# Flamingo-style block on eight cores: picked heads' bias rows by GpSimd gather, context value products in four-head steps, spline and packed weights issued later

## The chip, the cores and the metric

One Trainium2 chip, all 8 cores. Each core runs the same program on its own batch entry (256 rows of 256 values), with the same weights. Everything is fp32. The time is the device time of the slowest core, in microseconds.

## The reference, cut to what matters

Four residual stages follow one another: (a) a masked cross attention to the context, (b) a gated expert layer with 4 experts, (c) an eight-head attention to the context followed by a KAN layer (a base product and spline products), (d) self-attention with a mixture of heads (each row picks 2 of 8) and then (f) a mixture of 16 experts. The parts that the change touches:

```python
# stage c: eight heads of 32 columns; probabilities times values
out = jnp.einsum('bhqk,bhkd->bqhd', attn, vh)            # -> layernorm -> kan_linear
# kan_linear: base = silu(x) @ base_w.T ; plus splines(x) @ (spline_w * scaler).T

# stage d: two picked heads of eight
gates = _topk_gates(x @ gate_w, 2)
q = (jnp.einsum('bsd,edh->bseh', x, q_w) + q_b) * HD ** (-0.5)
...                                                       # scores, relative bias, softmax, context
out = jnp.einsum('bqeh,ehd,bqe->bqd', ctx, o_w, gates)
return out + jnp.einsum('bqe,ed->bqd', gates, o_b)
```

`q_b` (8 x 128) and `o_b` (8 x 256) are the two head biases: a row needs only the two rows of each that belong to its picked heads.

## The kernel before

The 256 rows are two tiles of 128 (`t` = 0 and 1, written `/0` and `/1` in step names). The order of the work is written out by hand: `ORDER` lists for each engine the steps it runs, in program order; a step `name:arg/tile` calls the function of that name in the engine's part. Engines meet through semaphores alone (`Signal` counts them). Each engine is in order: a step that waits holds up all steps behind it on its engine.

Steps that the change and the prediction speak of:

- **SyncE (SP)** issues the loads from one queue: the opening weights, four expert units (`load_unit(0..3)`, 1 MB each in two transfers), then `wq`, the spline scaler, two spline groups, the two head biases (`BQ`, `BO`) and the packed remainder `load_packed("base")`. The last is one transfer of 2711.5 KB that holds the KAN base weights and all of stage d's weights. Units 4 to 7 follow; unit `u` waits until the slot's earlier user, `down:(u-4)` of both tiles, is through.
- **ScalarE (ACT)** runs `up:e/t` (the expert layer's ReLU, L956), `c_scores:j/t` (exp, L978), `c_probs`, and one step `halve_base` (L997), which waits for the packed remainder and halves the base weights. It stands in `ORDER` between `c_scores:1/0` and `c_scores:2/0`, and `up:3/1` comes after.
- **TensorE (PE)** runs `up`, `down:e/t` (hidden columns times the expert's second matrix, 128x256 products), `c_probs:j/t` (transposes of two heads' probabilities), `c_values:j/t` (value products of two heads, 32 output columns each; four such steps a tile), then `kan_mm`, and stage d: `d_one_hot/t` transposes the one-hot of the picked heads, `d_picked/t` adds `BQ` times that one-hot to the picked queries while turning them into columns, `d_columns/t` transposes the head gates, and `d_sum:0/t` begins with gates times `BO`. Steps named `..._idle` are unread products that keep the engine at work.
- **VectorE (DVE)** finds the best two heads (`d_best`), builds one-hots, picks the queries (`d_pick`, eight predicated copies a tile, L1392), and adds up the results (`d_out`, `ff_stats`, `ff_norm`).
- **GpSimd (POOL)** takes powers for the norms and, in `f_fetch`, gathers the picked experts' bias rows with an indirect DMA (L516).

A matmul of fp32 operands shows as two records in the trace. Bank and buffer rules: `c_probs:j` with j >= 2 reuses the buffer that the value products of step j-2 read.

Of the kernel before, what the change touches and what calls it, by code (L numbers as in the profile page):

```python
# [9 lines left out]
U32 = mybir.dt.uint32  # L10
# [59 lines left out]
def places(*sizes):  # L70
    at, table = 0, {}
    for name, n in sizes:
# [29 lines left out]
        c_probs:1/0 c_scores:3/0 c_residual/0 c_probs:2/0 c_values:0/0 c_values:1/0 c_turn/1 c_probs:3/0 c_query/1  # L102
        c_values:2/0 c_values:3/0 c_result/0 c_scores:0/1 c_scores:1/1 c_probs:0/1 kan_turn/0 c_scores:2/1
        c_probs:1/1 c_scores:3/1 c_residual/1 c_values:0/1 c_values:1/1 c_probs:2/1 kan_base/0 c_probs:3/1
        c_values:2/1 c_values:3/1 kan_mm:0/0 c_result/1 kan_mm_lower:0/0 kan_mm:1/0 kan_mm_lower:1/0 kan_turn/1
        kan_idle:0/0 kan_idle:0/1 kan_idle:1/0 d_turn/0 kan_base/1 d_values_gate/0 d_keys/0 d_query:0/0
        d_query:1/0 kan_mm:0/1 kan_mm_lower:0/1 kan_mm:1/1 kan_mm_lower:1/1 d_one_hot/0 d_picked/0 kan_idle:1/1
        d_turn/1 d_rel:0/0 d_rel:1/0 d_values_gate/1 d_query:0/1 d_keys/1 d_query:1/1 d_one_hot/1 d_scores/0
        scores_idle:0/0 d_columns/0 d_picked/1 d_probs:0/0 d_probs:1/0 d_values:0/0 d_rel:0/1 d_rel:1/1
        d_values:1/0 d_columns/1 d_scores/1 heads_idle:0/0 d_heads:0/0 d_heads:1/0 d_sum:0/0 d_sum:1/0 d_probs:0/1  # L110
# [40 lines left out]
        kan_power/1 src_power/0 src_power/1 d_fill/0 d_fill/1 ff_power/0 f_fetch/0 ff_power/1 f_fetch/1  # L151
# [37 lines left out]
def build_program(nc, x_in, ctx_t, mask, opening, packed, rows, bias_q, bias_e, bias_o, bias_f, spline_w, spline_s,  # L189
                  units, out):  # L190
    with ExitStack() as ctx:
# [19 lines left out]
        NPAD = HD + 2 * 256 + T * (P + RANKS * P)  # L211
        PAD = sb("zero_padded", [P, NPAD])
        BQ, BE, BO = PAD[:, 0:HD], PAD[:, 128:384], PAD[:, 384:640]
        gT = [PAD[:, 640 + t * P:640 + (t + 1) * P] for t in range(T)]
        OHT = [PAD[:, 896 + t * 256:896 + (t + 1) * 256] for t in range(T)]
# [59 lines left out]
        LG = each("logits", [P, EF])  # L275
        picks, picked_rows = each("picked_experts", [P, 2], U32), each("picked_bias_rows", [P, 2 * 256])
# [250 lines left out]
        def _(pe):  # L527
# [154 lines left out]
            def c_probs(t, j):  # L682
# [882 lines left out]
```

## Time and profile before

| | us |
|---|---|
| median of 3 runs | 162.57 (162.36 to 162.95) |
| the profiled execution's own time | 162.11 |
| its span, slowest core (core 3) | 160.4 |
| spans of the eight cores | 159.1 to 160.4 |
| PE busy in the span | 149.3 (93%) |
| DVE, ACT, POOL busy | 104.7, 64.4, 15.6 |

The span is the time from the first to the last instruction of a core; about 1.7 us lie around it. A row of the timeline gives start, duration, engine and line, operation, output and inputs, number of merged instructions, and in brackets how long the engine was idle before it and what ended that. "PE psum L529" is any plain matmul, since one helper line issues them all.

### The profile page before, as it was taken

The numbers are of one execution on the slowest core, as the hardware profiler recorded it, in microseconds if no ns is written. First come the engines' busy times: TensorE is split into PE (matmuls) and PEld (weight loads), VectorE is DVE, ScalarE is ACT, GpSimd is POOL, SyncE is SP. The second block draws the span as 40 slices with busy tenths as digits, with TensorE's granted clock in tenths as the row PEclk, the third lists the DMA queues.
The fourth block names the chain that finished last, engine by engine and source line by source line (L and its number), as shares of the span: only waits on it lengthen the run. The fifth ranks groups of instructions, "written<-read, shape, count | busy, mean of one in ns | idle before, by whom it ended". The sixth has DMA issues, their size and how long they took to land.

```text
span 160.4 us, 2637 instructions; the slowest of 8 cores (159.1 to 160.4 us)
## 1 busy us (share of the span) xinstructions
PE 149.3 (93%) x884; PEld 122.6 (76%) x884; DVE 104.7 (65%) x326; ACT 64.4 (40%) x205; POOL 15.6 (10%) x28
## 2 busy tenths in 40 slices
PE   6989999999999988789999998999979999999991
PEld 6658899979978853457876786578858989998880
DVE  0073575126948596898779986778354585768994
ACT  3015133953555353895048003147136250482020
POOL 8120110001000010100110001000001051310000
PEclk9999999999999999999999999999999999999999
DMA  4999999999580599300000000111200011020001
GB/s 113 242 295 294 215 298 358 335 343 331 223 267 3 137 274 254 124 0 0 6 0 0 0 0 0 67 39 64 46 3 0 6 33 33 0 69 0 0 0 65
DMA packets 6436, 18.19 MB, mean 113 GB/s; under 512 B 772, under 2 KB 2968, under 8 KB 6040
## 3 DMA queue, kind: packets, MB, share of 16 engines
q1 hardware_dynamic: 5512, 16.73, 34.9%
q10 hardware_dynamic: 720, 0.79, 1.7%
q0 software_dynamic: 192, 0.52, 1.1%
q8 instruction: 7, 0.11, 0.3%
q14 instruction: 5, 0.04, 0.1%
HBM read 17.25 MB, written 0.79 MB: 112 GB/s over the span
## 4 chain that ended last, share of the span: by engine, by line
PE 77%; DMA 7%; ACT 6%; DVE 4%; issue 2%; ACTq 1%; DVEq 0%; SPq 0%; POOL 0%
PE psum L529 72%; DMA x_loaded<-in_x_in 4%; DMA room_late_tile<-rel_rows 2%; PE psum L554 2%; DMA rel_rows<-room_late_tile 2%; PE psum L689 1%; ACT room_late_tile L1048 1%; ACT room_probs_tile L978 1%; DVE probs_columns_tile L1293 1%; ACT room_late_tile L1011 1%; PE psum L788 1%; ACT probs_columns_tile L986 1%; ACT room_late_tile L1060 1%; PE psum L807 1%; ACTq L1074 1%
## 5 line engine op out<-in xcount | busy, mean ns | idle before, releaser
L529 PE MATMUL psum<-normed_columns_tile,w_slot 128*128 128x128 f32 x256 | 30.9, 276 | 0.0
L529 PEld LDWEIGHTS psum<-normed_columns_tile,w_slot 128*128 128x128 f32 x256 | 30.2, 192 | 0.8 <-issue 0.5
L529 PE MATMUL psum<-w_slot,hidden_columns_tile 128*128 128x256 f32 x128 | 29.7, 381 | 0.3 <-issue 0.2
L529 PEld LDWEIGHTS psum<-w_slot,hidden_columns_tile 128*128 128x128 f32 x128 | 23.4, 190 | 4.4 <-issue 1.7
L956 ACT ACTIVATE hidden_columns_tile<-psum,packed_weights 128x128 f32<-128x128 f32 x64 | 17.9, 378 | 12.7 <-PE psum L529 12.6
L500 POOL TENSOR_TENSOR rstd_tile<-rstd_tile,minus_half 128x1 f32<-128x1 f32 (+1 forms) x12 | 6.9, 577 | 98.5 <-DVE rstd_tile L1115 98.5
L1458 DVE SCALAR_TENSOR_TENSOR residual_rows_tile<-psum,gates_tile,residual_rows_tile 128x256 f32<-128x256 f32 x30 | 13.8, 481 | 2.5 <-PE psum L529 1.8
L529 PE MATMUL psum<-spline_weights,room_late_tile 128*128 128x256 f32 x64 | 14.4, 381 | 0.0
L529 PEld LDWEIGHTS psum<-spline_weights,room_late_tile 128*128 128x128 f32 x64 | 12.0, 190 | 2.2 <-issue 0.6
L529 PE MATMUL psum<-packed_weights,normed_columns_tile 128*128 128x512 f32 (+3 forms) x40 | 10.8, 398 | 0.1
L978 ACT ACTIVATE room_probs_tile<-psum,neg_max_tile 128x256 f32<-128x256 f32 x16 | 7.4, 470 | 5.8 <-DVE neg_max_tile L1286 5.8
L529 PE MATMUL psum<-packed_weights,room_late_tile 128*128 128x256 f32 (+1 forms) x40 | 9.3, 378 | 0.0
L1277 DVE SCALAR_TENSOR_TENSOR x_tile<-psum,gates_tile,x_tile 128x256 f32<-128x256 f32 x8 | 3.8, 478 | 7.6 <-PE psum L529 7.6
L529 PEld LDWEIGHTS psum<-packed_weights,normed_columns_tile 128*128 128x128 f32 x40 | 6.1, 190 | 3.0 <-issue 2.4
L529 PEld LDWEIGHTS psum<-packed_weights,room_late_tile 128*128 128x128 f32 x40 | 7.4, 190 | 1.0
L529 PE MATMUL psum<-ctx_columns,ident 128*128 128x256 f32 x32 | 8.0, 383 | 0.0
L529 PE MATMUL psum<-c_head_keys,query_columns_tile 128*128 128x512 f32 x16 | 7.9, 593 | 0.0
L1392 DVE COPY_PREDICATED room_late_tile<-one_hot_tile,psum 128x256 f32<-128x256 int32 x16 | 7.1, 443 | 0.9
L1286 DVE TENSOR_REDUCE neg_max_tile<-psum 128x2 f32<-128x512 f32 x8 | 5.5, 686 | 3.2 <-PE psum L529 3.2
L689 PEld LDWEIGHTS psum<-ident,room_probs_tile 128*128 128x128 f32 x32 | 3.6, 140 | 4.7 <-ACT room_probs_tile L978 4.2
L689 PE MATMUL psum<-ident,room_probs_tile 128*128 128x128 f32 x32 | 5.0, 279 | 2.2 <-ACT room_probs_tile L978 1.8
L529 PEld LDWEIGHTS psum<-ctx_columns,ident 128*128 128x128 f32 x32 | 5.8, 190 | 0.8 <-ACT probs_columns_tile L1053 0.2
(181 smaller groups left out, 224.2 us busy)
## 6 DMA issues: line engine op xcount, KB each, us to landing
w_slot<-in_units SPq DMA_DIRECT2D x16, 512.0 KB, 11.2
packed_weights<-in_packed SPq DMA_DIRECT2D x1, 2711.5 KB, 26.0
spline_weights<-in_spline_w SPq DMA_DIRECT2D x2, 1024.0 KB, 22.6
first_weights<-in_opening SPq DMA_DIRECT2D x6, 128.0 KB, 5.7
packed_weights<-in_packed SPq DMA_DIRECT2D x1, 512.0 KB, 8.7
rel_rows<-room_late_tile SPq DMA_DIRECT2D x2, 256.0 KB, 2.3
bias_rows<-in_rows SPq DMA_DIRECT2D x1, 328.5 KB, 8.2
ctx_columns<-in_ctx_t ACTq DMA_DIRECT2D x2, 128.0 KB, 3.7
```

Source lines behind the costliest of these rows:

```text
L500: nc.gpsimd.tensor_tensor(rstd[t][:, 0:n], rstd[t][:, 0:n], minus_half[:, 0:n], ALU.pow).then_inc(rstd_ready.sem, 1)
L529: return pe.matmul(o, a, b, start=start, stop=stop)
L554: last = pe.transpose(o, XN[t][:, c * P:(c + 1) * P], ident[:, :])
L689: last = pe.transpose(PS[t][:, 2, a:a + P], PC[t][j % 2][:, h, c * P:(c + 1) * P], ident[:, :])
L788: last = pe.transpose(PS[t][:, 1 + r, c * P:(c + 1) * P], BS[t][:, r, c * P:(c + 1) * P], ident[:, :])
L807: last = pe.transpose(PS[t][:, 1 + half, h * P:(h + 1) * P], EX[t][:, half * EH + h, :], ident[:, :])
L956: last = nc.scalar.activation(HID[t][n % 2][:, h, :], hidden(t, n)[:, h, :], ACT.Relu, bias=bias[:, h:h + 1])
L978: last = nc.scalar.activation(PC[t][j % 2][:, h, :], halves(t, j % 2)[:, h, :], ACT.Exp, bias=nmax[t][:, k:k + 1], accum_out=sums[t][:, k: ...
L1277: v.scalar_tensor_tensor(X[t][:, :], PS[t][:, 2 + e % 2, 0:256], gates[t][:, e:e + 1], X[t][:, :], ALU.mult, ALU.add).then_inc(down_added. ...
L1286: v.tensor_reduce(nmax[t][:, j * HEADS:(j + 1) * HEADS], halves(t, j % 2), AX_X, ALU.max, negate=True).then_inc(sc_max.sem, 1)
L1392: ins = v.copy_predicated(QS[t], OH[t][:, :, e:e + 1].bitcast(I32).broadcast_to((P, RANKS, HD)), PS[t][:, half, h * HD:(h + 1) * HD].rearr ...
L1458: ins = v.scalar_tensor_tensor(total, halves(t, 2 + n % 2)[:, h, :], gates[t][:, e:e + 1], QR[t][:, :], ALU.mult, ALU.add)
```

## The change

Three edits in one:

1. **Head biases.** The one-hot transposes, the gate transposes, their two copies on ScalarE and the two bias products (`BQ`, `BO`) are gone. VectorE copies the two head indices (`heads`, at the end of `d_best`), and a new GpSimd step `d_fetch:k/t` gathers two rows of `q_b` (k = 0) and two of `o_b` (k = 1) for each of the 128 rows of a tile. `d_picked` adds the gathered query rows through products with the identity; a new VectorE step `d_bias/t` adds the gathered output rows, weighted, into `QR`.
2. **Value products.** `c_values:a/t` takes four heads at once, so there are two steps a tile instead of four; it waits for both copies of the probabilities' columns.
3. **Loads.** The spline loads wait for `down:1/0`, and the packed remainder waits for `down:0/1`.

```diff
             load_packed("wq", wq_in)
+            sp.wait_ge(*down_mm.at(0, 2))
             sp.dma_start(scaler[:, :, :], ...).then_inc(spline_in[0], 16)
             for g in range(KGROUPS):
                 sp.dma_start(SW[...], spline_w[g]).then_inc(spline_in[g], 16)
-            sp.dma_start(BQ[0:EA, :], bias_q).then_inc(biases_in, 16)
-            sp.dma_start(BO[0:EA, :], bias_o).then_inc(biases_in, 16)
+            sp.wait_ge(*down_mm.at(1, 1))
             load_packed("base", late_in)
...
+            def d_fetch(t, k):
+                pool.wait_ge(*heads_found.at(t, 1))
+                table, rows, n, fetched = ((bias_q, query_rows, HD, query_rows_fetched), (bias_o, picked_rows, 256, head_rows_fetched))[k]
+                for r in range(RANKS):
+                    nc.gpsimd.indirect_dma_start(rows[t][:, r * n:(r + 1) * n], None, table,
+                                                 bass.IndirectOffsetOnAxis(ap=heads[t][:, r:r + 1], axis=0)
+                                                 ).then_inc(fetched[t], 16)
...
-            def c_values(t, j):
-                pe.wait_ge(*pt_ready[j % 2].at(t, j // 2 + 1))
+            def c_values(t, a):
+                for copied in pt_ready:
+                    pe.wait_ge(*copied.at(t, a + 1))
                 pe.wait_ge(*vc_ready.both(1))
-                for h in range(HEADS):
-                    e = j * HEADS + h
-                    a, r = divmod(e, H1 // C)
-                    for c in range(C):
+                for c in range(C):
+                    for r in range(H1 // C):
+                        e = a * (H1 // C) + r
                         last = mm(PS[t][r * HD1:(r + 1) * HD1, 3, a * P:(a + 1) * P], ...)
...
             def d_picked(t):
-                pe.wait_ge(biases_in, 32)
-                pe.wait_ge(*oht_ready.at(t, 1))
-                pe.wait_ge(*picked.at(t, 2))
-                mm(PS[t][:, 2, 0:RANKS * P], BQ, OHT[t], True, False)
+                pe.wait_ge(*kd_ready.at(t, 1))
+                pe.wait_ge(query_rows_fetched[t], 16 * RANKS)
                 for r in range(RANKS):
-                    last = mm(PS[t][:, 2, r * P:(r + 1) * P], QS[t][:, r, :], ident[:, :], False, r == RANKS - 1)
+                    mm(PS[t][:, 2, r * P:(r + 1) * P], query_rows[t][:, r * HD:(r + 1) * HD], ident[:, :], True, False)
+                    pe.wait_ge(*picked.at(t, 2))
+                    last = mm(PS[t][:, 2, r * P:(r + 1) * P], QS[t][:, r, :], ident[:, :], False, True)
...
             def d_sum(t, half):
-                    pe.wait_ge(biases_in, 32)
-                    mm(PS[t][:, 0, 0:256], gT[t], BO, True, False)
...
             def d_best(t):
                 best(t, VD[:, t, HD:KV], RANKS, d_top)
+                v.tensor_copy(heads[t][:, :], topi[t][:, 0:RANKS]).then_inc(heads_found.sem, 1)
...
+            def d_bias(t):
+                dve.wait_ge(head_rows_fetched[t], 16 * RANKS)
+                for r in range(RANKS):
+                    settle(t)
+                    keep(t, v.scalar_tensor_tensor(QR[t][:, :], picked_rows[t][:, r * 256:(r + 1) * 256], gw[t][:, r:r + 1],
+                                                   QR[t][:, :], ALU.mult, ALU.add))
```

`d_gates` on VectorE also loses one small addition (the head gates). In VectorE's order `d_bias/t` stands ahead of `d_spread:0/0` for tile 0 and ahead of `d_out/1` for tile 1. In GpSimd's order the four fetches of a tile stand behind that tile's `src_power` (tile 0) and behind `d_fill/0` (tile 1).

SyncE's queue before, from the last expert unit of the first four on (`w_slot` is a unit's weights, `packed_weights 128x512` is `wq`, `128x5423` the packed remainder):

```order
L425 DMA w_slot<-in_units 128x1024
L429 DMA packed_weights<-in_packed 128x512
L446 DMA spline_scaler<-in_spline_s 128x512
L448 DMA spline_weights<-in_spline_w 128x2048 x2
L450 DMA zero_padded<-in_bias_q 8x128
L451 DMA zero_padded<-in_bias_o 8x256
L429 DMA packed_weights<-in_packed 128x5423
L424 DMA w_slot<-in_units 128x1024 [waits down_mm]
```

The same stretch now:

```order
L424 DMA w_slot<-in_units 128x1024
L428 DMA packed_weights<-in_packed 128x512
L446 DMA spline_scaler<-in_spline_s 128x512 [waits down_mm]
L448 DMA spline_weights<-in_spline_w 128x2048 x2
L428 DMA packed_weights<-in_packed 128x5423 [waits down_mm]
L423 DMA w_slot<-in_units 128x1024 [waits down_mm]
```

Two waits for PE's `down` steps now stand ahead of the spline loads and of the packed remainder; the two small bias loads are gone.

ScalarE around `halve_base` (L997), whose wait `late_in` is the landing of the packed remainder. These rows stand in the same order in both kernels:

```order
L978 ACTIVATE room_probs_tile,exp_sums_tile<-psum,neg_max_tile 128x256 [waits sc_max]
L978 ACTIVATE room_probs_tile,exp_sums_tile<-psum,neg_max_tile 128x256
L997 ACTIVATE packed_weights<-packed_weights 128x512 [waits late_in]
L978 ACTIVATE room_probs_tile,exp_sums_tile<-psum,neg_max_tile 128x256 [waits pt_mm,sc_max]
L978 ACTIVATE room_probs_tile,exp_sums_tile<-psum,neg_max_tile 128x256
L956 ACTIVATE hidden_columns_tile<-psum,packed_weights 128x128 [waits up_mm,down_mm]
L956 ACTIVATE hidden_columns_tile<-psum,packed_weights 128x128 x3
```

Nothing moved here; the last two rows are `up:3/1`, which stands behind `halve_base`.

TensorE in stage d before, from the last KAN products of tile 1 to `d_rel` of tile 0 (`room_late_tile` beside `ident` is the picked queries, `zero_padded` the bias product, `ctx_columns,ident` a filler):

```order
L529 MATMUL psum<-spline_weights,room_late_tile 128x256 x16
L756 MATMUL psum<-ident,one_hot_tile 8x128 x2
L529 MATMUL psum<-zero_padded 128x256
L529 MATMUL psum<-ident,room_late_tile 128x128 x2
L529 MATMUL psum<-ctx_columns,ident 128x256 x2
L554 MATMUL psum<-ident,normed_rows_tile 128x128 x2
```

And now:

```order
L536 MATMUL psum<-spline_weights,room_late_tile 128x256 x16
L536 MATMUL psum<-ident,picked_query_rows_tile 128x128
L536 MATMUL psum<-ident,room_late_tile 128x128
L536 MATMUL psum<-ident,picked_query_rows_tile 128x128
L536 MATMUL psum<-ident,room_late_tile 128x128
L536 MATMUL psum<-ctx_columns,ident 128x256 x2
L561 MATMUL psum<-ident,normed_rows_tile 128x128 x2
```

The transposes of the one-hot are gone, and one 256-wide product became two of 128, each ahead of its picked query.

## Rows read from the trace of the kernel before

**Rows 1.** Chain of work that ended last, page part 4, share by engine.
```profile
PE 77%; DMA 7%; ACT 6%; DVE 4%; issue 2%; ACTq 1%; DVEq 0%; SPq 0%; POOL 0%
```

**Rows 2.** DMA throughput in 40 slices of 4.01 us, page part 2.
```profile
GB/s 113 242 295 294 215 298 358 335 343 331 223 267 3 137 274 254 124 0 0 6 0 0 0 0 0 67 39 64 46 3 0 6 33 33 0 69 0 0 0 65
```

**Rows 3.** PE timeline: `down:1/0`, `down:0/1`, and `down:1/1`, `down:2/1`, `down:3/1`.
```profile
31.16 1.89 PE L529 MATMUL psum<-w_slot,hidden_columns_tile 128*128 128x256 f32 x8
...
40.57 1.89 PE L529 MATMUL psum<-w_slot,hidden_columns_tile 128*128 128x256 f32 x8
...
50.32 5.34 PE L529 MATMUL psum<-w_slot,hidden_columns_tile 128*128 128x256 f32 x24
```

**Rows 4.** ACT timeline: `halve_base`, first of `c_scores:2/0`, and `up:3/1`.
```profile
48.69 0.64 ACT L997 ACTIVATE packed_weights<-packed_weights 128x512 f32<-128x512 f32 x1
51.25 0.48 ACT L978 ACTIVATE room_probs_tile<-psum,neg_max_tile 128x256 f32<-128x256 f32 x1 [1.92 <-DVE neg_max_tile L1286]
...
52.25 1.14 ACT L956 ACTIVATE hidden_columns_tile<-psum,packed_weights 128x128 f32<-128x128 f32 x4
```

**Rows 5.** SyncE's queue timeline: packed remainder, and unit 4's first transfer.
```profile
19.59 1.10 SPq L429 DMA_DIRECT2D packed_weights<-in_packed  x1
42.56 0.35 SPq L424 DMA_DIRECT2D w_slot<-in_units  x1
```

**Rows 6.** DMA issues, page part 6: count, KB each, us to landing.
```profile
packed_weights<-in_packed SPq DMA_DIRECT2D x1, 2711.5 KB, 26.0
...
picked_bias_rows_tile<-in_bias_f,picked_experts_tile POOLq DMA_INDIRECT x4, 2.8
```

**Rows 7.** Tile view of w_slot, one 512 KB transfer issued at 52.29.
```profile
DMA to landing us min/median/max: 5.1/5.1/5.1
```

**Rows 8.** Value products alone, two stretches: length, PE, PEld, DVE, clock, DMA, GB/s.
```profile
57.00:59.00 2.00, 0.66 (x16) 0.40 (x16) 0.00 (x0) 1.00 0.99 317
...
71.00:74.00 3.00, 1.27 (x16) 0.74 (x16) 0.00 (x0) 1.00 0.00 0
```

**Rows 9.** PE timeline, tile 0: one-hot transposes and bias product.
```profile
96.05 0.38 PE L756 MATMUL psum<-ident,one_hot_tile 128*8 128x128 f32 x2
96.94 0.67 PE L529 MATMUL psum<-zero_padded 128*128 128x256 f32 x2 [0.51 <-ACT zero_padded L1031]
```

**Rows 10.** DVE timeline: picks of tile 0, norm and picks of tile 1.
```profile
92.48 3.88 DVE L1392 COPY_PREDICATED room_late_tile<-one_hot_tile,psum 128x256 f32<-128x256 int32 x8
...
98.48 0.41 DVE L1119 TENSOR_SCALAR normed_rows_tile<-x_tile,mean_var_tile,rstd_tile 128x256 f32<-128x256 f32 x1 [0.81 <-POOL rstd_tile L500]
...
102.67 3.88 DVE L1392 COPY_PREDICATED room_late_tile<-one_hot_tile,psum 128x256 f32<-128x256 int32 x8
```

**Rows 11.** Groups by line: the copy of the picked experts' indices.
```profile
L1205 DVE COPY picked_experts_tile<-top_index_tile 128x2 uint32<-128x2 uint32 x2 | 0.3, 160 | 0.0
```

**Rows 12.** POOL timeline: the first gather of a tile's expert bias rows.
```profile
129.35 1.20 POOL L516 DMA_INDIRECT picked_bias_rows_tile<-in_bias_f,picked_experts_tile  x1 [8.46 <-DVE picked_experts_tile L1205]
```

**Rows 13.** ACT timeline: the copy of tile 1's picked queries.
```profile
107.97 0.36 ACT L1039 ACTIVATE room_late_tile<-psum 128x256 f32<-128x256 f32 x1
```

**Rows 14.** PE timeline: `d_probs:0/1`, `d_sum:0/1`'s bias product, `f_turn/1`.
```profile
118.61 0.44 PE L788 MATMUL psum<-ident,room_late_tile 128*128 128x128 f32 x2 [0.97 <-ACT room_late_tile L1048]
...
127.52 0.60 PE L529 MATMUL psum<-zero_padded 128*128 128x256 f32 x2
127.95 3.63 PE L529 MATMUL psum<-packed_weights,room_late_tile 128*128 128x256 f32 x16
...
135.85 0.38 PE L554 MATMUL psum<-ident,normed_rows_tile 128*128 128x128 f32 x2
```

**Rows 15.** DVE timeline: `ff_norm/1`, and one addition of a gathered row.
```profile
133.68 0.41 DVE L1119 TENSOR_SCALAR normed_rows_tile<-residual_rows_tile,mean_var_tile,rstd_tile 128x256 f32<-128x256 f32 x1 [0.70 <-POOL rstd_tile L500]
...
143.18 0.48 DVE L1265 SCALAR_TENSOR_TENSOR residual_rows_tile<-picked_bias_rows_tile,top_weights_tile,residual_rows_tile 128x256 f32<-128x256 f32 x1
```

**Rows 16.** Stretch behind the last matmul: length, five busy times, clock, DMA, GB/s.
```profile
160.00:162.00 2.00, 0.00 (x0) 0.00 (x0) 0.00 (x0) 0.00 (x0) 0.00 (x0) 0.50 0.00 0
```

More of the change, by code:

```diff
@@ L101 @@
         up:2/1 c_scores:0/0 c_scores:1/0 up:3/1 b_bias/1 c_probs:0/0 c_scores:2/0 down:1/1 down:2/1 down:3/1
[L102 to L110, printed above, removed]
+        c_probs:1/0 c_scores:3/0 c_residual/0 c_probs:2/0 c_values:0/0 c_turn/1 c_probs:3/0 c_query/1 c_values:1/0
+        c_result/0 c_scores:0/1 c_scores:1/1 c_probs:0/1 kan_turn/0 c_scores:2/1 c_probs:1/1 c_scores:3/1
+        c_residual/1 c_values:0/1 c_probs:2/1 kan_base/0 c_probs:3/1 c_values:1/1 kan_mm:0/0 c_result/1
+        kan_mm_lower:0/0 kan_mm:1/0 kan_mm_lower:1/0 kan_turn/1 kan_idle:0/0 kan_idle:0/1 kan_idle:1/0 d_turn/0
+        kan_base/1 d_values_gate/0 d_keys/0 d_query:0/0 d_query:1/0 kan_mm:0/1 kan_mm_lower:0/1 kan_mm:1/1
+        kan_mm_lower:1/1 d_picked/0 kan_idle:1/1 d_turn/1 d_rel:0/0 d_rel:1/0 d_values_gate/1 d_query:0/1 d_keys/1
+        d_query:1/1 d_scores/0 scores_idle:0/0 d_picked/1 d_probs:0/0 d_probs:1/0 d_values:0/0 d_rel:0/1 d_rel:1/1
+        d_values:1/0 d_scores/1 heads_idle:0/0 d_heads:0/0 d_heads:1/0 d_sum:0/0 d_sum:1/0 d_probs:0/1
         scores_idle:0/1 d_probs:1/1 d_values:0/1 heads_idle:0/1 f_turn/0 d_values:1/1 f_gate/0 f_up:0/0
@@ L210, in build_program @@
         ROW = sb("bias_rows", [P, NROWS])
[L211 to L215, printed above, removed]
+        PAD = sb("zero_padded", [P, 256 + T * P])
+        BE = PAD[:, 0:256]
+        gT = [PAD[:, 256 + t * P:256 + (t + 1) * P] for t in range(T)]
         ident = sb("ident", [P, P])
@@ L275, in build_program @@
         LG = each("logits", [P, EF])
+        heads, query_rows = each("picked_heads", [P, RANKS], U32), each("picked_query_rows", [P, RANKS * HD])
         picks, picked_rows = each("picked_experts", [P, 2], U32), each("picked_bias_rows", [P, 2 * 256])
@@ L332, in build_program @@
             sem(n) for n in ("wv0_in", "small_in", "c_keys_in", "wq_in", "late_in"))
-        rows_in, biases_in, spline_in = sem("rows_in"), sem("biases_in"), [sem(f"spline_in{g}") for g in range(KGROUPS)]
+        rows_in, spline_in = sem("rows_in"), [sem(f"spline_in{g}") for g in range(KGROUPS)]
         expert_bias_in = sem("expert_bias_in")
@@ L819, in d_sum @@
                     e = half * EH + h
[L820 removed]
+                    last = mm(PS[t][:, 0, 0:256], ET[t][:, e, :], o_w[:, e, :], e == 0, e == EA - 1)
                 if half:
@@ L1492, in _ @@
                 "d_rel": d_rel, "d_scores": d_scores, "d_factors": d_factors, "d_probs": d_probs, "d_spread": d_spread,
-                "d_heads": d_heads, "d_out": d_out, "ff_stats": ff_stats, "ff_norm": norm(LN_FF, QR),
+                "d_heads": d_heads, "d_bias": d_bias, "d_out": d_out, "ff_stats": ff_stats, "ff_norm": norm(LN_FF, QR),
                 "f_turn": second_half_turn(COL_FF, lambda t: XT[t][:, 1, :], "ln2_w", "ln2_b"),
```

62 lines of the change are left out of this document (23 added, 39 removed).

## The prediction, made before the result was known

> **What bounds the kernel now.** I read the chain that ended last first, then the timeline of each engine around the edited steps, then what the DMA queue does. The chain says that 77% of the span is TensorE [rows 1]: whatever makes PE wait in a stretch where it is back to back lands in the total. From 8 to 57 us and from 122 us to the end it is such a stretch, for instance `down:1/1` to `down:3/1`, 24 passes without a gap [rows 3]. Between 57 and 80 us and between 96 and 120 us the chain goes from engine to engine. So three places need their own sum: the expert stage (the loads), 57 to 75 us (the value products) and 96 to 136 us (the head biases).
>
> **Loads: spline.** They are released by the end of `down:1/0`, 31.16 + 1.89 = 33.05 us [rows 3]. They are 2.25 MB (two groups of 1 MB and the scaler). While the queue is full the core moves 331 to 358 GB/s, 342 on the mean of the slices from 24 to 40 us [rows 2]. A 512 KB transfer issued into a queue that had nothing left landed after 5.1 us [rows 7], of which 0.52 MB / 342 GB/s = 1.5 is bytes and 3.6 is start and spread; a gather of 128 rows landed after 2.8 us [rows 6], of which about 0.4 is bytes, so 2.4. These are my bounds for the start: 2.4 to 3.6, and I take 3.0 between them, as the large transfer has more to spread than the gather and the 5.1 us one had few bytes. Scaler and first group (1.3 MB, 3.8 us) are there at about 40 us, the rest at about 43. The first use of the spline weights on VectorE follows the gate step of tile 1 at about 41 us and has room of about 2 us behind it; the second group is used at 51 us. I cost this edit at nothing; the cover is that room.
>
> **Loads: the packed remainder.** This is the term that decides. Before, it was issued at 19.59 us [rows 5] and took 26.0 us [rows 6], so it was in SBUF at 45.6. `halve_base`, which waits for it, ran at 48.69 [rows 4]: 3.1 us of slack. Now its issue waits for `down:0/1`, which ends at 40.57 + 1.89 = 42.46 [rows 3]; unit 4, behind the same condition, was issued at 42.56 [rows 5]. It is 2711.5 KB = 2.78 MB [rows 6]. At 342 GB/s that is 8.1 us; at the 254 to 274 that the unit loads reached between 56 and 64 us, when they too began on an empty queue [rows 2], 10.5. It lands at 42.6 + 3.0 + 8.1 = 53.7 us, with bounds 42.6 + 2.4 + 8.1 = 53.1 and 42.6 + 3.6 + 10.5 = 56.7. (Were the fastest slice's 358 GB/s kept all the way, 52.8.)
>
> What is queued behind `halve_base` on ScalarE: the exps of `c_scores:2/0` and then `up:3/1`. From the first exp to the last ReLU they take 53.39 - 51.25 = 2.14 us, and `halve_base` itself 0.64 [rows 4]. So the hidden columns of `up:3/1` are ready 2.8 us after the landing: at 56.5 us. TensorE needs them for `down:3/1`, the last third of the 24 passes: 50.32 + 2/3 x 5.2 = 53.8 us [rows 3]. PE waits 2.7 us there, and everything behind it on every engine moves by that, since `c_stats/1`, `c_turn/1` and all of stage c hang on `down:3/1`. The rule: a landing at 51.0 us costs nothing, every us after it costs one. Bounds of this term: 53.1 gives 2.1, 52.8 gives 1.8, 56.7 gives 5.7. I take 2.7.
>
> The page DMA: Bandwidth & Descriptors of the Trainium skill, section Rules for kernel authors, says to issue a DMA early, compute, and wait late. Here the trace agrees with it, as the transfer issued at 19.59 had 3.1 us to spare [rows 4 to 6]; by this rule alone the edit can only cost, and the sum is the one above.
>
> **Value products.** It looks as if four heads side by side would use the array better. But the old steps did so where both were ready: 16 passes in 0.66 us, with `c_values:0/0` and `:1/0` behind each other. Where a wait stood between two steps (tile 1, 72 us) they took 1.27 busy, 0.66 for each eight [rows 8]. So eight passes of two heads take as long as sixteen of four: the merged step starts later in that one place, and ends with the old second step. I take 0, with 0.3 either way (half of 0.66), as the copy of `c_probs:2` now waits for both halves of the old pair.
>
> **Head biases, tile 0.** The transposes start at 96.05 and the bias product at 96.94, with 0.51 us of waiting for ScalarE's copy [rows 9]: 0.9 us of PE time goes. But VectorE, not PE, sets when the next step can run: its picks end at 92.48 + 3.88 = 96.36, then come `src_stats/1`, the power on GpSimd, and the norm at 98.48 [rows 10]; PE's `d_turn/1` follows the norm. So the 0.9 becomes idle time. VectorE gets one more copy of two indices ahead of its picks, 0.16 us long [rows 11], of which some 0.1 is added to a pipelined row: +0.1. The gathers of tile 0 have over 8 us and are hidden.
>
> **Head biases, tile 1.** VectorE gets the same copy and loses one short addition and its wait, about -0.2 + 0.1; picks still end at about 102.67 + 3.88 = 106.55 [rows 10]. The query rows must be there by then. The indices are known at about 101.8, GpSimd starts some 0.3 later, issues a first gather in 1.2 us [rows 12] and a second behind it, which lands 2.8 us after its issue [rows 6]: 102.1 + 1.5 + 2.8 = 106.4 us. That is a margin of 0.15 to VectorE. Behind the picks then stand three 128-wide products (0.21 each, 0.64 in all) where two of 0.43 stood: some 0.3 sooner, but ScalarE copied the picked queries only at 107.97, when its exps were through [rows 13]. Taken together -0.1, with bounds -0.3 and +1.2 (a fetch later by one issue of 1.2 us).
>
> **Output bias.** `d_bias/0` puts two additions of 0.48 us [rows 15] ahead of tile 0's spreading, so `d_sum/0` ends about 1.0 later, less the bias product it loses; PE waited 0.97 us there for tile 1's exp [rows 14]. Cover 0.97 + 0.43, need 1.0: 0, and up to +0.3 if the products start late. For tile 1 the bias product goes from a full stretch of PE: 127.95 - 127.52 = 0.43 us [rows 14], a gain. `d_bias/1` delays `ff_norm/1`, now ending at 133.68 + 0.41 = 134.1, while PE reaches `f_turn/1` at 135.85 [rows 14, 15]: 1.75 us of room for about 1.0. Hidden; without that cover it would cost 1.0.
>
> **Sum.** +2.7 (remainder) + 0 (spline) + 0 (value products) + 0.1 - 0.1 (indices, tile 1) - 0.43 (bias product) = +2.3 us. The profiled execution took 162.11, so it would take 164.4; the median of the runs shown is 0.46 above it, so I add the same difference to the median: 162.57 + 2.3 = 164.8 us.
>
> **Rivals.**
>
> *A. As above, clock holds:* 164.8. Chance 0.48. Own range 163.8 to 166.4.
>
> *B. The wait also drops TensorE's clock.* A pause of nearly 3 us is three times longer than any inside the kernel, where 0.97 us left the clock at its high level [rows 14]. At the end, after the last matmul, the granted clock shows 0.50 of the upper level, that is 1.2 instead of 2.4 GHz, within 3 us [rows 16]. If it falls at `down:3/1`, the work behind runs at half rate until it rises: 3 us of passes would take 1.5 us more, one core of eight is enough. 166.3 us. Chance 0.20. The page TensorE: Matmul & The Clock Gate of the Trainium skill, part 1, says that the low clock is the default and that only activity releases it; by that rule this case is the one to expect once the wait is long.
>
> *C. The load is hidden anyway.* It decides at a landing of 51.3 us: below it the lost bias product (0.43) outweighs the wait. That asks for the 2.78 MB in 8.7 us from issue, 320 GB/s with no start at all, or 2.4 us of start and 440 GB/s; no slice shows over 358 [rows 2]. For it: with its own traffic stopped the core's queue is short, and other cores may finish theirs at other times. Then 162.2 us, and below 161.8 if stage d's chain loses some of its waits too. Chance 0.17, of which 0.08 for the latter.
>
> *D. The gathers come late in tile 1.* The margin is 0.15 us; with one issue more, PE, ScalarE, the relative-bias rows' trip through DRAM and all behind it move by up to 1.2. On top of A: 165.8. Chance 0.11.
>
> *E. Part of the wait is given back.* Between 57 and 80 us PE itself waits for others; if 1.5 us of the shift is taken up there, 163.3. Against it: those others hang on `down:3/1` as well. Chance 0.04.
>
> **How the numbers follow.** The likeliest is A, 164.8. The range reaches from C's side to B's upper part: 162.5 to 167.3. A change under 0.5% (0.8 us) can't be told from none here. Faster by more than that needs below 161.8: that part of C, 0.08. Within 0.5% (161.8 to 163.4): the rest of C, E and A's lowest edge, 0.14. Slower: 0.78.
>
> **What the changed profile would show.** Right: the packed remainder issued near 42.6, landing near 53.7; an idle time of ScalarE ahead of the halving of about 4 us; PE idle 2 to 3 us ahead of `down:3/1`, released by the ReLU of ScalarE; the stretches from 57 us on shifted by as much; value products of 16 passes in 0.66 us in all four places; PE idle ahead of `d_turn/1`; one 0.43 us product less between 122 and 136 us. Wrong: a halving without a wait, or query rows landing after 106.6 plus the shift, or the clock below its upper level between 57 and 62 us.

## The result, and the profile of the changed kernel

The changed kernel took 168.25 us (median of 5 runs, 166.35 to 169.02), the kernel before 162.36 beside it (161.83 to 162.95): a ratio of 1.0315, 95% interval 1.0266 to 1.0364. (One of the five runs, 169.02, fell in a slower state that programs on all eight cores sometimes show, and the ratio leaves it out.) It is slower by 3.2%. The prediction was 164.8 with a range to 167.3: the direction was right, the size was not.

The page of the changed kernel, first the span, then the shares of the chain that ended last, then three rows in 40 slices of 4.16 us. They answer to [rows 1, 2].

```profile
span 166.5 us, 2627 instructions; the slowest of 8 cores (159.6 to 166.5 us)
...
PEclk9999999999999857999999999999999999999999
...
GB/s 129 231 215 315 227 300 272 11 154 244 253 318 283 268 249 330 154 0 0 0 6 0 0 63 32 0 95 105 64 39 0 4 4 63 0 66 1 0 0 63
...
PE 66%; DVE 16%; issue 6%; ACT 5%; DMA 4%; POOL 1%; DVEq 1%; ACTq 1%
```

Three things are new: slices 14 to 16 with a clock below the upper level (54 to 67 us); "issue" with 6% of the chain, where there was 2%; and VectorE with 16% for 4%, as the chain of this core runs through VectorE's gate and picks from 92.7 to 114.3 us. The cores are far apart too: before, their spans lay between 159.1 and 160.4 us, now between 159.6 and 166.5 (the table below). Cores 1, 3 and 4 have the spans that they had before (160.0, 160.4 and 159.6). The metric is the slowest core, 2. Its queue of SyncE and page part 6, against [rows 5, 6]:

```profile
33.56 0.33 SPq L446 DMA_DIRECT2D spline_scaler<-in_spline_s  x1
...
42.96 0.33 SPq L428 DMA_DIRECT2D packed_weights<-in_packed  x1
43.40 0.36 SPq L423 DMA_DIRECT2D w_slot<-in_units  x1
...
packed_weights<-in_packed SPq DMA_DIRECT2D x1, 2711.5 KB, 12.5
```

The remainder is issued at 42.96 and lands 12.5 us later, at 55.4. ScalarE's timeline there (`halve_base`, the exps of `c_scores:2/0`, `up:3/1`), which answers to [rows 4]:

```profile
55.46 0.63 ACT L990 ACTIVATE packed_weights<-packed_weights 128x512 f32<-128x512 f32 x1 [6.18 <-DMA packed_weights<-in_packed]
55.99 0.46 ACT L971 ACTIVATE room_probs_tile<-psum,neg_max_tile 128x256 f32<-128x256 f32 x1
...
56.89 1.14 ACT L949 ACTIVATE hidden_columns_tile<-psum,packed_weights 128x128 f32<-128x128 f32 x4
```

ScalarE stands for 6.18 us with two exps and the four ReLUs queued behind the halving. TensorE's chain in that stretch, and below it what was 24 passes in one row of [rows 3]:

```profile
50.09 4.31 PE psum L536 x18
54.41 3.72 issue
58.13 3.75 PE psum L536 x8
```

```profile
50.79 3.62 PE L536 MATMUL psum<-w_slot,hidden_columns_tile 128*128 128x256 f32 x16
58.13 3.75 PE L536 MATMUL psum<-w_slot,hidden_columns_tile 128*128 128x256 f32 x8 [3.72 <-issue]
```

The views name this pause "issue", no releaser; the ReLUs, queued behind the halving, show the cause: from the halving's start to `down:3/1` it is 2.67 us on every core. The eight passes of `down:3/1` span 3.75 us here and 1.97 on core 0, because the clock fell. The same stretches of core 2 and then of core 0 (length, busy of PE, PEld, DVE, ACT, POOL, granted clock, DMA share, GB/s):

```profile
55.00:57.00 2.00, 0.00 (x0) 0.00 (x0) 0.59 (x1) 1.54 (x6) 0.00 (x0) 1.00 1.03 315
57.00:58.00 1.00, 0.00 (x0) 0.00 (x0) 0.00 (x0) 1.00 (x4) 0.00 (x0) 0.67 1.02 197
58.00:60.00 2.00, 1.87 (x5) 1.55 (x6) 0.00 (x0) 0.03 (x1) 0.00 (x0) 0.50 0.92 238
60.00:62.00 2.00, 2.00 (x7) 1.53 (x6) 0.01 (x1) 0.00 (x0) 0.00 (x0) 0.50 0.83 236
62.00:64.00 2.00, 2.00 (x6) 1.09 (x5) 1.23 (x4) 0.60 (x1) 0.55 (x1) 0.50 1.05 260
64.00:66.00 2.00, 1.97 (x25) 1.15 (x23) 1.28 (x3) 0.87 (x4) 0.00 (x0) 0.96 0.97 377
```

```profile
58.00:60.00 2.00, 1.85 (x9) 1.63 (x10) 0.00 (x0) 0.05 (x1) 0.00 (x0) 1.00 0.87 225
```

In this table "wait" is PE's pause ahead of `down:3/1`; "to the splines" is the time from the start of `down:3/1` to the first spline product, which was 19.6 us on every core before.

| core | halving starts | wait | `down:3/1` starts | to the splines | mean clock | span |
|---|---|---|---|---|---|---|
| 0 | 55.48 | 3.2 | 58.15 | 19.64 | 0.997 | 163.6 |
| 1 | 51.77 | 1.1 | 54.45 | 19.66 | 0.999 | 159.9 |
| 2 | 55.46 | 3.7 | 58.13 | 22.62 | 0.980 | 166.5 |
| 3 | 52.15 | 1.3 | 54.82 | 19.65 | 0.996 | 160.3 |
| 4 | 51.53 | 1.3 | 54.21 | 19.65 | 0.999 | 159.6 |
| 5 | 54.51 | 3.3 | 57.18 | 21.19 | 0.985 | 164.1 |
| 6 | 53.72 | 3.2 | 56.39 | 21.30 | 0.990 | 164.7 |
| 7 | 54.51 | 3.7 | 57.19 | 21.35 | 0.990 | 165.2 |

The mean of the halving starts is 53.6 us, almost the 53.7 that was forecast for the landing, but the cores lie 4 us apart. Core 2 alone sums up so: `down:3/1` at 58.13 instead of its own 53.61, +4.5; the clock, 22.62 instead of 19.58, +3.0; the spline products as long as before; from their end to the end of the span 62.9 instead of 63.7, -0.8. That is +6.8 of the span (159.7 to 166.5), or +6.1 against core 3, the slowest before.

Behind the splines I read core 3, undisturbed and the core of the rows of before. TensorE, for [rows 9, 14]:

```profile
97.16 0.38 PE L536 MATMUL psum<-ident,picked_query_rows_tile 128*128 128x128 f32 x2
...
100.16 0.44 PE L561 MATMUL psum<-ident,normed_rows_tile 128*128 128x128 f32 x2 [0.77 <-DVE normed_rows_tile L1104]
...
107.78 0.46 PE L536 MATMUL psum<-ident,picked_query_rows_tile 128*128 128x128 f32 x2 [0.25 <-issue]
...
118.94 0.38 PE L783 MATMUL psum<-ident,room_late_tile 128*128 128x128 f32 x2
...
127.44 0.60 PE L802 MATMUL psum<-ident,room_late_tile 128*128 128x128 f32 x4
127.87 3.63 PE L536 MATMUL psum<-packed_weights,room_late_tile 128*128 128x256 f32 x16
...
135.77 0.38 PE L561 MATMUL psum<-ident,normed_rows_tile 128*128 128x128 f32 x2
```

VectorE, the second half of tile 1's picks, then `d_bias/0` and `d_bias/1`, for [rows 10, 15]:

```profile
105.84 1.88 DVE L1376 COPY_PREDICATED room_late_tile<-one_hot_tile,psum 128x256 f32<-128x256 int32 x4 [0.23 <-DVE room_late_tile L1376]
...
111.83 1.02 DVE L1423 SCALAR_TENSOR_TENSOR residual_rows_tile<-picked_bias_rows_tile,top_weights_tile,residual_rows_tile 128x256 f32<-128x256 f32 x2
...
131.56 1.01 DVE L1423 SCALAR_TENSOR_TENSOR residual_rows_tile<-picked_bias_rows_tile,top_weights_tile,residual_rows_tile 128x256 f32<-128x256 f32 x2
```

GpSimd, tile 1's two gathers of query rows, for [rows 12]:

```profile
103.30 1.02 POOL L516 DMA_INDIRECT picked_query_rows_tile<-in_bias_q,picked_heads_tile  x1 [0.88 <-DVE picked_heads_tile L1195]
104.59 0.95 POOL L516 DMA_INDIRECT picked_query_rows_tile<-in_bias_q,picked_heads_tile  x1 [0.27 <-issue]
```

PE takes up the query rows 0.06 us behind the end of the picks (105.84 + 1.88 = 107.72): on this core they were there, as on cores 0, 1, 2, 4 and 5. On cores 6 and 7 they were late, and TensorE stood for 1.39 and 0.87 us; core 6, whose second gather took 4.2 us from issue to landing:

```profile
112.17 0.46 PE L536 MATMUL psum<-ident,picked_query_rows_tile 128*128 128x128 f32 x2 [1.39 <-DMA picked_query_rows_tile<-in_bias_q,picked_heads_tile]
```

Neither core sets the time here. The wait of 0.97 us ahead of `d_probs:0/1` [rows 14] is gone, the row at 118.94 has no bracket. The bias product between 127.44 and 127.87 is gone.

### The profile page after: what moved, and what is told of

Same layout as the page of the kernel before. It is cut to its first block, busy times and chain, and to the rows that moved or that the text cites. A ratio compares the mean times of both kernels' runs of the same rounds, so it can differ in the third digit from the quotient of the medians.

```text
span 166.5 us, 2627 instructions; the slowest of 8 cores (159.6 to 166.5 us)
## 1 busy us (share of the span) xinstructions
PE 150.5 (90%) x878; PEld 123.1 (74%) x878; DVE 106.3 (64%) x330; ACT 63.2 (38%) x201; POOL 23.0 (14%) x36
## 4 chain that ended last, share of the span: by engine, by line
PE 66%; DVE 16%; issue 6%; ACT 5%; DMA 4%; POOL 1%; DVEq 1%; ACTq 1%
PE psum L536 60%; DVE room_late_tile L1376 4%; DMA x_loaded<-in_x_in 4%; PE psum L696 2%; PE psum L561 2%; DVE room_late_tile L1411 1%; ACT room_probs_tile L971 1%; PE psum L802 1%; DVE room_late_tile L1326 1%; DVE probs_columns_tile L1279 1%; ACT room_late_tile L1004 1%; POOL rstd_tile L499 1%; DVE room_late_tile L1324 1%; DVE bn_stats_tile L1093 1%; DVE room_late_tile L1333 1%
## 5 line engine op out<-in xcount | busy, mean ns | idle before, releaser
L536 PE MATMUL psum<-w_slot,hidden_columns_tile 128*128 128x256 f32 x128 | 31.7, 398 | 4.0 <-issue 3.9
L536 PEld LDWEIGHTS psum<-w_slot,hidden_columns_tile 128*128 128x128 f32 x128 | 24.4, 199 | 8.8 <-issue 5.8
L536 PE MATMUL psum<-c_head_keys,query_columns_tile 128*128 128x512 f32 x16 | 8.7, 648 | 0.0
L696 PE MATMUL psum<-ident,room_probs_tile 128*128 128x128 f32 x32 | 5.5, 298 | 2.3 <-ACT room_probs_tile L971 1.7
## 6 DMA issues: line engine op xcount, KB each, us to landing
packed_weights<-in_packed SPq DMA_DIRECT2D x1, 2711.5 KB, 12.5
```

The source lines that it names most:

```text
L536: return pe.matmul(o, a, b, start=start, stop=stop)
L696: last = pe.transpose(PS[t][:, 2, a:a + P], PC[t][j % 2][:, h, c * P:(c + 1) * P], ident[:, :])
```

## The experiments

Ratios are to the kernel before on the same chip, with 95% intervals. Two theories stood at the start. **Loads**: the whole loss is the late remainder, by the wait and by the clock that falls in it. **Gathers**: a part of it comes from stages c and d.

**1. The late loads alone**, in the kernel before.

```diff
             load_packed("wq", wq_in)
+            sp.wait_ge(*down_mm.at(0, 2))
             sp.dma_start(scaler[:, :, :], spline_s...)
...
+            sp.wait_ge(*down_mm.at(1, 1))
             load_packed("base", late_in)
```

> The kernel before with only the two new waits ahead of the spline loads and of the packed remainder. Theory 1 (the packed remainder lands at 51.5 to 55.5 us, ScalarE waits for it, PE waits behind ScalarE and on the cores with the longest wait its clock falls): the whole loss is here, 167 to 170 us, with the halving at 51.5 to 55.5 us and a granted clock under 1 on the slowest core. Theory 2 (the gathers by GpSimd are what costs): 162 to 163 us.

167.71 us, ratio 1.0326 [1.0281, 1.0371]: all of the change's loss. The same picture on its slowest core, 2:

```profile
54.91 0.63 ACT L999 ACTIVATE packed_weights<-packed_weights 128x512 f32<-128x512 f32 x1 [6.07 <-DMA packed_weights<-in_packed]
```

```profile
57.58 3.75 PE L531 MATMUL psum<-w_slot,hidden_columns_tile 128*128 128x256 f32 x8 [3.61 <-issue]
```

Core 0 paused longer than that and kept its clock: its eight passes take 1.97 us, and its mean clock is 1.000.

```profile
57.95 1.97 PE L531 MATMUL psum<-w_slot,hidden_columns_tile 128*128 128x256 f32 x8 [3.77 <-issue]
```

**2. The other parts alone**: the changed kernel without both waits of SyncE.

```diff
-            sp.wait_ge(*down_mm.at(0, 2))
...
-            sp.wait_ge(*down_mm.at(1, 1))
```

> The changed kernel with the two waits taken out, so that all loads are issued as before; gathers and four-head steps stay. Theory 1: 161.5 to 162.5 us, the lost bias product of 0.43 us gained and stage d otherwise as before; the halving at about 48.7 us without a wait. Theory 2: 167 us or more, as in the changed kernel. By a third reading (the trip of tile 1's relative-bias rows through DRAM was shorter in the changed kernel only because its cores no longer ran in step) that trip is back at about 6.6 us here.

162.11 us, 0.998 [0.9952, 1.0008]. No loss is left and no gain above what can be told. The gather theory falls as a cause of the loss.

The gathers are not free, though. On seven of the eight cores TensorE waited 0.99 to 1.30 us for tile 1's query rows, and `d_probs:0/0` began 1.8 to 2.1 us behind the last pick, where before it was 1.1 to 1.4. Core 4, whose second gather took 4.0 us to land:

```profile
107.28 0.46 PE L534 MATMUL psum<-ident,picked_query_rows_tile 128*128 128x128 f32 x2 [1.28 <-DMA picked_query_rows_tile<-in_bias_q,picked_heads_tile]
```

In return VectorE's wait for tile 1's relative rows was 0.6 to 1.9 us instead of 2.0 to 3.0. The third reading held in part: that trip took 5.0 to 6.2 us from the write's issue to the first scores, where it had taken 5.6 to 6.7 before and 5.0 to 5.2 on seven cores of the changed kernel. No core is back at 6.6.

**3. The remainder split.** Its first 512 columns, which `halve_base` reads, are loaded early; the other 2455.5 KB late, with a wait of their own where stage d first reads them. Nothing is left out.

```diff
-PARTS = ("depth_gate", "wk", "wq", "base")
+PARTS = ("depth_gate", "wk", "wq", "base", "q_w")
...
+            load_packed("base", late_in)
             sp.wait_ge(*down_mm.at(0, 2))
...
-            load_packed("base", late_in)
+            load_packed("q_w", rest_in)
```

> The changed kernel with the packed remainder cut in two: the KAN base weights (256 KB), which the halving needs, are issued early behind the query weights; the other 2455 KB still wait for the same step, and PE waits for them only at its first step that uses them, at 85 us. Theory 1: no wait at the halving, 161.5 to 162.5 us, as with early loads. If late loads cost by what they do to DMA or memory traffic and not by the one wait: well above that, 164 or more.

162.79 us, 1.0018 [0.9987, 1.0049]. The 24 passes are one row again, although 2.5 MB still land late:

```profile
48.57 0.65 ACT L992 ACTIVATE packed_weights<-packed_weights 128x512 f32<-128x512 f32 x1
```

```profile
50.20 5.34 PE L537 MATMUL psum<-w_slot,hidden_columns_tile 128*128 128x256 f32 x24
```

**4. Wait kept, clock held.** Eight products that nobody reads (`unread` issues two at each call) stand between `down:2/1` and `down:3/1`.

```diff
-c_scores:2/0 down:1/1 down:2/1 down:3/1
+c_scores:2/0 down:1/1 down:2/1 down_idle/1 down:3/1
...
+            def down_idle(t):
+                for _ in range(4):
+                    unread(PS[t][:, 0, 0:256])
```

> The changed kernel with eight unread 128x256 products on PE between down:2/1 and down:3/1, 3.5 us of work where PE waits. The landing stays as late. Theory 1 with the clock as its second part: the clock stays at its upper level on all cores, down:3/1 starts at 57 to 58 us on the slowest, and the time is 164 to 165.5 us; cores whose load lands early lose what the fillers take beyond their wait. If the clock's fall cost nothing: 168 us, as without fillers.

166.34 us, 1.0243 [1.0217, 1.0269]; more than I expected. Against the changed kernel's 1.0315 the program got back 0.7%, some 1.2 us, and the two intervals just overlap. Core 0, whose halving started at 55.89, later than any of the changed kernel:

```profile
54.59 3.62 PE L536 MATMUL psum<-ctx_columns,ident 128*128 128x256 f32 x16
58.57 1.97 PE L536 MATMUL psum<-w_slot,hidden_columns_tile 128*128 128x256 f32 x8 [0.36 <-issue]
```

```profile
58.00:60.00 2.00, 1.64 (x8) 1.31 (x8) 0.00 (x0) 0.47 (x2) 0.00 (x0) 1.00 0.81 184
```

No core fell there: every core's mean clock is 0.995 or more in each of the four executions, where each of the five executions of the changed kernel has four or five cores at 0.990 or less. (Core 0 itself had kept its clock in the changed kernel too.) From `down:3/1` to the end of its span this core took 164.1 - 58.57 = 105.5 us, core 2 of the changed kernel 166.5 - 58.13 = 108.4: the fall is worth 2.9 us to a core with core 2's clock, the wait itself the larger part.

My expectation missed for two reasons. The landing came later on core 0 than I had allowed, so that `down:3/1` started at 58.57 and not by 58. And the slowest core was core 3 (span 164.5). Its `down:3/1` started at 57.66 without a wait, but in stage d TensorE stood for 1.78 us ahead of the query rows. The picks had ended at 110.54 and the keys' copy at 107.3, so of that step's waits only the gather is left, though the view names no releaser:

```profile
112.14 0.46 PE L536 MATMUL psum<-ident,picked_query_rows_tile 128*128 128x128 f32 x2 [1.78 <-issue]
```

The Trainium skill, page TensorE: Matmul & The Clock Gate, part 1, has the low clock as the default that only activity lifts. By that rule work in the pause should hold it; these runs agree, as no core fell with the fillers. Not every pause without work brings a fall, though: core 0 of experiment 1 kept 1.00 through 3.77 us.

**5. The four-head value products alone**, in the kernel before.

```diff
-c_residual/0 c_probs:2/0 c_values:0/0 c_values:1/0 c_turn/1 ...
+c_residual/0 c_probs:2/0 c_values:0/0 c_turn/1 ...
...
-            def c_values(t, j):
-                pe.wait_ge(*pt_ready[j % 2].at(t, j // 2 + 1))
+            def c_values(t, a):
+                for copied in pt_ready:
+                    pe.wait_ge(*copied.at(t, a + 1))
```

> The kernel before with only the value products in steps of four heads. My theory (eight passes of two heads already take as long as sixteen of four): within 0.3 us of before, 162.1 to 162.7, and each of the four places shows 16 passes in about 0.65 us. If four heads side by side used the array better than the old order did: about 1 us faster, 161.4.

162.21 us, 0.9984 [0.9958, 1.0011]: no difference, as expected. Its four places show 16 passes in 0.64 or 0.65 us each, and in the changed kernel too sixteen passes take what sixteen took in [rows 8]:

```profile
64.95 0.65 PE L536 MATMUL psum<-probs_columns_tile,c_value_rows 128*32 128x128 f32 x16
...
68.02 0.64 PE L536 MATMUL psum<-probs_columns_tile,c_value_rows 128*32 128x128 f32 x16
...
75.89 0.64 PE L536 MATMUL psum<-probs_columns_tile,c_value_rows 128*32 128x128 f32 x16
```

**6. One wait less**: the remainder follows the spline weights at once, near 34 us.

```diff
-            sp.wait_ge(*down_mm.at(1, 1))
             load_packed("base", late_in)
```

> The changed kernel without the second of its two waits: spline and packed remainder are both issued at the end of down:1/0 (33 us). Theory 1 says the time follows from the landing of the packed remainder alone: nothing up to 51.0 us, then one us per us, and the clock's fall on top where the pause reaches about 3 us. 5.1 MB from 33 us on: at 342 GB/s landing at 51, time 162.2; at the 280 GB/s that the changed kernel's slices show, landing at 54, time 165 or more. The halving's start less 51 must be the wait of down:3/1 on each core.

165.75 us, 1.0225 [1.0169, 1.0281]. The transfer took 19.7 us behind 2.25 MB of splines, the halving began at 51.6 to 53.8, and on four cores the clock fell. Issuing it 9 us sooner brought the slowest core's landing forward by 1.6 us only, since it stood behind the splines' bytes; from 34 to 54 us core 2 moved 210 to 333 GB/s. So the first wait alone is late enough to hurt. On core 2 a pause of 2.9 us was enough for the clock:

```profile
56.50 2.90 PE L535 MATMUL psum<-w_slot,hidden_columns_tile 128*128 128x256 f32 x8 [2.90 <-issue]
```

```profile
57.00:59.00 2.00, 2.00 (x7) 1.62 (x6) 0.00 (x0) 0.00 (x0) 0.00 (x0) 0.59 0.85 252
```

**7. The reader moved instead of the load**: both late loads stay, `halve_base` goes behind `c_result/0`.

```diff
-        c_query/0 up:2/1 c_scores:0/0 c_scores:1/0 halve_base c_scores:2/0 up:3/1 c_probs:1/0 c_scores:3/0
-        c_turn/1 c_probs:3/0 c_query/1 c_result/0 c_scores:0/1 ...
+        c_query/0 up:2/1 c_scores:0/0 c_scores:1/0 c_scores:2/0 up:3/1 c_probs:1/0 c_scores:3/0
+        c_turn/1 c_probs:3/0 c_query/1 c_result/0 halve_base c_scores:0/1 ...
```

> The changed kernel with both waits kept, but the halving of the base weights moved on ScalarE from ahead of c_scores:2/0 to behind c_result/0 (62 us, where ScalarE has nothing to do). Theory 1: the late load is then harmless, 162.0 to 163.0 us, no pause of PE ahead of down:3/1 and the clock at its upper level. If late loads cost by anything else than this one place in ScalarE's order: 165 or more.

162.43 us, 0.9992 [0.9961, 1.0023]. With every transfer as late as in the changed kernel the loss is gone:

```profile
51.70 1.14 ACT L949 ACTIVATE hidden_columns_tile<-psum,packed_weights 128x128 f32<-128x128 f32 x4
...
61.06 0.62 ACT L990 ACTIVATE packed_weights<-packed_weights 128x512 f32<-128x512 f32 x1
```

So the 3.2% hung on one place in ScalarE's order: an instruction that nobody needed before the base product of tile 0 stood ahead of one that TensorE needed at 53.8 us.

**8. The output-bias gathers alone**, in the kernel before: query biases as before, `d_bias/0` behind `d_heads/0`.

```diff
-kan_power/1 src_power/0 src_power/1 d_fill/0 d_fill/1
+kan_power/1 src_power/0 d_fetch/0 src_power/1 d_fill/0 d_fetch/1 d_fill/1
...
-        d_spread:0/0 d_spread:1/0 d_heads/0 d_scores:0/1
+        d_spread:0/0 d_spread:1/0 d_heads/0 d_bias/0 d_scores:0/1
```

> The kernel before with only the output bias gathered by GpSimd (two gathers a tile, none of them waited for by the picked queries), the query bias as before, loads early, d_bias of tile 0 put behind d_heads, where VectorE waits for the DRAM trip. Theory: the bias product of 0.43 us goes from PE between 122 and 136 us and nothing is added to the path, 161.7 to 162.1 us, faster than before and than the changed kernel with early loads. Rival: the gathers in themselves slow VectorE or the DRAM trip of the relative rows, then 162.4 or more.

163.08 us, 1.0027 [0.9995, 1.0059]: the expected gain did not come. From `f_turn/0` to `f_turn/1` it takes 13.85 us instead of 14.28, the forecast 0.43. But ahead of tile 0's scores VectorE waited for the relative rows on several cores, 1.58 us on core 7, where before the longest of the eight was 0.28. TensorE stood for 1.45 us behind it on that core, and its clock fell there too:

```profile
109.10 1.09 PE L789 MATMUL psum<-ident,room_late_tile 128*128 128x128 f32 x4 [1.45 <-ACT room_late_tile L1043]
```

```profile
110.00:112.00 2.00, 2.00 (x8) 1.76 (x8) 0.82 (x6) 1.25 (x6) 0.00 (x0) 0.50 0.03 8
```

**9 and 10. Does tile 1's gather delay those rows?** It is issued at 102 us, SyncE asks for the rows at 102.8. Here GpSimd holds it until they have landed; 9 is built on 8, and 10, on 7, holds the output-bias gather only.

```diff
+                if t == 1:
+                    pool.wait_ge(bias_in[0], 32)
                 for r in range(RANKS):
```

> The kernel before with the output-bias gathers alone, as in the last run of that kind, and one wait more: GpSimd issues tile 1's two gathers only when tile 0's relative rows have landed. Theory (the gathers of tile 1, issued at 102.0 and 103.3 us, shared the DMA engines with the relative rows that SyncE asks for at 102.8, and made them land up to 1.6 us late): the first product scores of the mixture follow the last pick by 0.3 to 0.7 us on every core, as before, where the unheld version had 0.36 to 2.0; the 0.43 us between the tiles' feed-forward turns stay gained; 161.9 us on a chip whose kernel before takes 162.4 (ratio 0.997). Rival (the spread of that wait has nothing to do with the gathers): waits of 1 us and more for the relative rows on some cores again, and 162.5 to 163.1 us. Second rival (the held gathers now delay tile 1's relative rows or its edge fill): the first wait is gone, and the next one, before tile 1's scores, grows instead; 162.4 to 163.

> The changed kernel with the halving later in ScalarE's order and tile 1's output-bias gather held until tile 0's relative rows have landed; tile 1's query gather is issued when the picks are known, as in the changed kernel. Theory (contention of the output-bias gather with the relative rows): the wait before tile 0's scores shrinks from 0.34 to 1.8 us to at most 1 us, since the query gather still falls there; 162.0 us (ratio 0.997), the best version of all parts of the change together. Rival (no contention, or the query gather alone does it): the wait keeps its spread up to 1.8 us and the time stays at 162.4.

Number 9: 162.91 us, 0.9983 [0.9962, 1.0004]. Number 10: 162.89, 0.9984 [0.9962, 1.0006]. Core 2 of number 9, with no gather near:

```profile
107.88 0.42 DVE L1404 CUSTOM_DVE_ANT_0 room_late_tile<-psum,room_late_tile 128x256 f32<-128x256 f32 x1 [1.32 <-DMA room_late_tile<-rel_rows]
```

The contention theory falls for number 9: the wait kept its spread, 1.32 and 1.22 us on two cores, and tile 1's rows came later too. In number 10 VectorE's wait ahead of tile 0's scores was at most 0.38 against 1.39 in 7 (the longest that the views put down to the rows there is 1.03), but TensorE still waited up to 1.29 us for the query rows; one profiled run each settles nothing.

Over all the runs one pattern shows. In the three kernels without a gather in stage d (before, 1, 5) VectorE waited ahead of tile 0's scores for 0.38 us at most on any of 24 cores. In eight of the nine kernels with gathers it waited 0.8 us or more on some core. So something in the gather edit goes with this wait, and number 9 shows that it is not tile 1's output-bias gathers alone. Which part it is stays open.

No version is told apart from the kernel before in either direction where the halving does not wait: 2, 5, 7, 9 and 10 lie between 0.998 and 0.9992, 3 and 8 at 1.0018 and 1.0027, and all their intervals hold 1.

## Why the prediction was wrong, step by step

- **Packed remainder, +2.7: this step failed**, and with it the sum. The issue time held on core 2 (42.6 forecast, 42.96), so did the rule (2.8 us from landing to `up:3/1` ready; measured 2.67 from the halving's start to `down:3/1`). The landing, 53.7, was worked out for one core at a mean rate and is nearly the mean of the eight; the time is that of the slowest core, 55.4. The term measured +4.5 on core 2. My upper bound, 56.7, held it, but I took the value for a typical core. I had also left out the two transfers of 512 KB issued 0.4 and 0.8 us behind it, in the same queue; no run shows whether they delayed it. This term alone takes 164.8 to 166.6, still inside my range. It is the next one, which the sum had at nothing, that takes the time beyond it.
- **The clock, nothing in the sum: this step failed too; B should have been the likeliest.** It had 0.20, and I priced it at 1.5 us. The clock fell on four of eight cores, among them the slowest, and cost 1.5 to 1.7 us on three and 3.0 on core 2. One core of eight was enough, as the rival said; I did not carry that into its chance. The price assumed 3 us of passes at the low level, which fits cores 5 to 7; on core 2 the low level lasted from before 58 us to 64.
- **Spline loads, 0:** right. The spline steps had no wait of their own, and in experiment 7 the loads stayed late at no cost.
- **Value products, 0:** right (experiment 5).
- **Head biases, +0.1 and -0.1:** right on core 2, which sets the time; there the query rows were there when the picks ended. On other cores **D happened**: 1.39 and 0.87 us of waiting on cores 6 and 7, 0.99 to 1.30 on seven cores of experiment 2. My margin of 0.15 us rested on 2.8 us from a gather's issue to its landing [rows 6], read from gathers near 129 us; here it was 4.2 (core 6) and 4.0 (experiment 2, core 4). I had put this at 0.11. TensorE's saving on tile 0 turned into the 0.77 us ahead of `d_turn/1`, as forecast.
- **Output bias, -0.43:** the product went, 13.90 us for 14.28 between the feed-forward turns, and `d_bias/0` and `d_bias/1` were covered. But from the splines' end to the end of the span core 2 gained 0.8 and core 1 even 1.5 (62.9 us for 64.4), more than the product. The trip of the relative rows through DRAM lies in that stretch: for tile 1's rows VectorE waited 0.70 us instead of 2.41 on core 2, 0.84 instead of 2.94 on core 1. That wait varies in every kernel, so I claim no more than 0.4 as the edit's.
- **C:** not seen in the changed kernel; no core's halving went without a wait, the least pause of PE was 1.1 us. Cores 1, 3 and 4 made theirs up behind the splines. **E:** did not happen between 57 and 80 us; on core 1 the shift at `down:3/1`, 54.45 for 53.17, stands at the splines as 74.11 for 72.75.

The page DMA: Bandwidth & Descriptors of the Trainium skill, section Rules for kernel authors, has a DMA issued early and waited for late. Experiment 7 agrees as to the wait: moved behind `c_result/0`, it cost nothing (162.43 us). That the late issue then did no harm either is what this run adds.

## What to carry to other kernels

Size a late load by the landing of the slowest core: here the slowest of eight cores that load together lay 1.8 us above the mean (experiment 4: 2.3). Before a load is delayed, find its first reader in an in-order queue and what stands behind that reader; moving the reader can cost nothing where moving the load costs 3%. Where a forecast has TensorE pause about as long as it did here, count the clock's fall as part of the likely case: of the 14 pauses of 2.3 to 4.0 us ahead of `down:3/1` in the changed kernel, 1 and 6, 11 were followed by one. And do not take a gather's time from a stretch elsewhere in the kernel for a margin of 0.15 us: it varied by more than 1 us.

## What the runs showed of the hardware

- The same transfer of 2711.5 KB, issued between 41.5 and 43.5 us on the eight cores, took 9.8 to 12.5 us and landed between 51.5 and 55.4. In the 10 us from 45 to 55 core 2 moved 305 GB/s; core 4 moved 456 and 390 in two stretches of 2 us.
- The granted clock fell to 0.50 after pauses of TensorE of 3.7 us (changed kernel, core 2), 2.3 to 2.9 (experiment 6) and 1.45 (experiment 8, core 7), and did not after 3.2 us on core 0 of the changed kernel and 3.77 us on core 0 of experiment 1. The pause's length alone does not tell; my 0.97 us "that left the clock high" was too little to build a chance on.
- A gather of 128 rows landed 2.8 us after its issue in the kernel before, near 129 us, and 4.0 and 4.2 us after it on the two cores above. Of experiment 2's cores, the seven that waited for the query rows also waited for tile 0's relative rows (0.22 to 0.81 us), and the eighth for neither.
- After pauses of 3.7 us on both, the fall cost core 7 1.7 us and core 2 3.0: core 2's clock stayed at 0.50 about twice as long as that of cores 5 to 7.
